# An adaLN transformer block on one core: the order of the work ahead of the first attention scores is changed

**Profile.** One profiled execution on the slowest core, in us unless ns is written; L12 is line 12 of the kernel. 1 busy time (PEld: TensorE's weight loads), 2 busy tenths in 40 slices (PEclk: granted clock), 3 DMA queues, 4 the chain that ended last, 5 costly groups with the idle time before them and its releaser, 6 DMA issues. The chain is left out here.

```text
span 907.6 us, 13997 instructions
## 1 busy us (share of the span) xinstructions
PE 876.4 (97%) x4138; PEld 722.0 (80%) x4138; DVE 766.7 (84%) x1013; ACT 694.3 (76%) x1678; POOL 546.2 (60%) x468
## 2 busy tenths in 40 slices
PE   5989999999999999999999999999999998899998
PEld 4768888888888888788888888878888776678887
DVE  4899898989888988988898889888988997978555
ACT  3788888888888888888888888878788787563342
POOL 2557665766585757566757565756676587752222
PEclk9999999999999999999999999999999999999999
DMA  9010001000100001000100010001000000000001
GB/s 276 21 47 12 1 1 36 13 1 1 35 12 0 0 9 38 0 0 1 46 0 0 2 46 0 0 1 46 0 0 0 1 1 0 1 1 7 19 23 47
DMA packets 18568, 16.99 MB, mean 19 GB/s; under 512 B 3536, under 2 KB 17744, under 8 KB 18512
## 3 DMA queue, kind: packets, MB, share of 16 engines
q1 hardware_dynamic: 18512, 16.40, 5.8%
HBM read 14.30 MB, written 2.10 MB: 18 GB/s over the span
## 5 line engine op out<-in xcount | busy, mean ns | idle before, releaser
L766 PE MATMUL score<-qk 128*128 128x512 f32 x1536 | 404.6, 399 | 9.9 <-POOL qk L398 5.9
L1082 DVE TENSOR_REDUCE nmax<-score 128x1 f32<-128x1024 f32 x256 | 311.7, 1218 | 84.7 <-PE score L766 81.9
L766 PEld LDWEIGHTS score<-qk 128*128 128x128 f32 x1536 | 281.3, 189 | 74.0 <-ACT prob L632 9.4
L632 ACT ACTIVATE prob<-score,nmax 128x1024 f32<-128x1024 f32 x256 | 283.7, 1108 | 55.5 <-DVE nmax L1082 54.8
L1093 DVE SCALAR_TENSOR_TENSOR psumw<-prob,rz,psumw 128x1024 f32<-128x1024 f32 x224 | 315.3, 1408 | 0.2
L398 POOL TENSOR_TENSOR qk<-praw,qk 128x512 fp32r<-128x512 f32 x124 | 196.4, 1584 | 190.6 <-ACT qk L533 190.6
L410 POOL TENSOR_TENSOR attn<-attn,ysc 128x256 f32<-128x256 f32 x248 | 239.7, 969 | 69.0 <-ACT ysc L560 59.2
L530 ACT ACTIVATE praw<-proj 128x512 f32<-128x512 f32 x126 | 75.6, 600 | 63.9 <-PE proj L735 62.1
L560 ACT ACTIVATE ysc<-ybank,colsum 128x256 f32<-128x256 f32 x242 | 100.5, 469 | 10.2 <-POOL attn L410 7.7
L735 PE MATMUL proj<-hTh,wqkh 128*128 128x512 f32 x252 | 99.7, 395 | 0.2 <-ACT praw L530 0.2
L735 PE MATMUL proj<-hTh,wqkl 128*128 128x512 f32 x252 | 98.8, 392 | 0.0
(11 more groups left out here) (160 smaller groups left out, 1052.2 us busy)
## 6 DMA issues: line engine op xcount, KB each, us to landing
wraw<-in_L_attn_w_qkv SPq DMA_DIRECT2D x24, 256.0 KB, 2.9
x<-in_L_attn_x SPq DMA_DIRECT2D x4, 512.0 KB, 7.8
woraw<-in_L_attn_w_o SPq DMA_DIRECT2D x8, 256.0 KB, 2.6
out<-attn SPq DMA_DIRECT2D x16, 128.0 KB, 1.7
prob<-in_L_wmod SPq DMA_DIRECT2D x2, 512.0 KB, 6.7
wdraw<-in_L_ffn_wq_down SPq DMA_DIRECT2D x1, 704.0 KB, 4.5
attn<-in_L_ffn_wq_gate SPq DMA_DIRECT2D x1, 640.0 KB, 8.2
attn<-in_L_ffn_wq_up SPq DMA_DIRECT2D x1, 640.0 KB, 5.5
```

What stands on the lines that cost most here:

```text
L632: nc.scalar.activation(prob[:, t % 4, :], score[t % 2][:, :, :], ACT.Exp, bias=nmax[:, t % 4:t % 4 + 1], scale=1.0, accum_out=zsum[:, t % ...
L766: last = nc.tensor.matmul(score[buf][:, h, :], st[:, tile], mov[:, h * BANK:(h + 1) * BANK], start=n == 0, stop=n == 2)
L1082: nc.vector.tensor_reduce(nmax[:, t % 4:t % 4 + 1], score[t % 2][:, :, :], AX.XY, ALU.max, negate=True).then_inc(max_done, 1)
```

**Starting point.**

| | before |
|---|---|
| median of three runs | 907.82 us |
| profiled execution | 909.46 us, span 907.6 us |
| TensorE busy (PE) | 876.4 us, 97% |
| VectorE busy (DVE) | 766.7 us, 84% |
| ScalarE busy (ACT) | 694.3 us, 76% |
| GpSimd busy (POOL) | 546.2 us, 60% |
| TensorE busy, 0 to 10 us | 2.12 us |
| TensorE busy, 10 to 20 us | 7.16 us |
| first score matmul starts | 31.89 us |

**Task.**

```python
mod = (silu(c) @ wmod).reshape(2, 6, 1, -1)
sa, ca, ga, sb, cb, gb = (mod[:, i] for i in range(6))
ga = (2 * (ga >= 0) - 1) * maximum(abs(ga), 0.25)
gb = (2 * (gb >= 0) - 1) * maximum(abs(gb), 0.25)
h = layernorm(x) * (1 + ca) + sa
q, k, v = split_heads(h @ w_qkv)
x = x + ga * (softmax(q @ k.T / sqrt(128)) @ v) @ w_o
h = layernorm(x) * (1 + cb) + sb
gate, up = h @ Wg.T, h @ Wu.T          # Wg = (wq_gate - 128) * s_gate[:, None], Wu alike
x = x + gb * ((silu(gate) * up) @ Wd.T)
```

**Change tried.** The loads are issued in another order: `c`, the first modulation's weights, x block 0 in two halves, the q and k weights, then x blocks 1 to 3, the v weights and the second modulation's weights, which go into a buffer of their own. Norm block 0 is normalised, transposed and modulated ahead of the statistics and the rest of block 1, and its projections (q block 0, k block 0) come first; the groups are now done in the order 0, 2, 3, 1, and the scores of the first four steps wait for three of them. Norm block 2 moves into the first pair's steps 0 to 3, block 3 to steps 1 to 5, the second modulation to step 5, and the first gate and three FFN transposes to later steps. A small exponential on ScalarE stands ahead of the fourth group. The declarations of `exp_set`, `x_in0b` and `wv_in` are left out.

```diff
...
@@ -172,7 +173,7 @@
         colsum = sb("colsum", [P, UNITS, QT])
 
 
-        wmod = prob[:, 0:3, :].rearrange("p a n -> p (a n)").rearrange("p (c n) -> p c n", c=DC)
+        wmod = [m.rearrange("p (c n) -> p c n", c=DC) for m in (prob[:, 0, :], psumw[:, 1, :])]
         gtmp = wraw[:, 0:2, :, :].rearrange("p w c n -> p (w c n)")
         htmp = [attn[:, NT - TB:NT, :].rearrange("p (a t) d -> p a (t d)", a=2),
                 gtmp.rearrange("p (a n) -> p a n", a=2)]
@@ -204,9 +205,10 @@
 
 
         x_in = [sem(f"x_in{i}") for i in range(NB)]
+        x_in0b = sem("x_in0b")
         c_in, ffnw_in = sem("c_in"), sem("ffnw_in")
         wmod_in = [sem(f"wmod_in{m}") for m in range(2)] + [sem("wmodg_in")]
-        wqkv_in, wo_in = sem("wqkv_in"), sem("wo_in")
+        wqkv_in, wv_in, wo_in = sem("wqkv_in"), sem("wv_in"), sem("wo_in")
         stored = sem("stored")
         const_done, pool_chain, dve_chain = sem("const_done"), sem("pool_chain"), sem("dve_chain")
         siluc_done, scbc_done, mod_mm, gate_mm, gate_read, mod_done = (sem(n) for n in (
@@ -266,14 +268,18 @@
         ffn_banks += [("dn", k, min(2, HF - k), P) for k in range(0, HF, 2)] + [("dn", HF, 1, P)]
 
 
-        FFN_AT = dict(enumerate((4, 6, 7, 9, 11, 12, 14, 16, 22, 24)))
+        FFN_AT = dict(enumerate((6, 7, 8, 9, 11, 12, 14, 16, 22, 24)))
         FFN_OF = {t: k for k, t in FFN_AT.items()}
         FFN_Y = 2 * -(-GU // 4)
-        GATE_AT = (3, 5)
+        GATE_AT = (4, 5)
         assert len(ffn_banks) == len(FFN_AT) and DC == 2
 
 
-        HT_AT = {2: 0, 3: 1}
+        FIRST = (0, 2, 3, 1)
+
+        HT_AT = {2: (2, 0), 3: (2, 1), 4: (3, 0), 5: (3, 1)}
+
+        MOD_AT = 5
 
         GUARD_AT = (4, 6, 8, 10)
 
@@ -310,26 +316,31 @@
             def load_wo(p):
                 sp.dma_start(woraw[:, :, :], wo_v[:, bass.ds(p * 2, 2), :]).then_inc(wo_in, 16)
 
-            def load_x(n):
-                sp.dma_start(x[:, n * TB:(n + 1) * TB, :], x_v[:, n * TB:(n + 1) * TB, :])\
-                  .then_inc(x_in[n], 16)
-
-            def load_wmod(kind, n, signal):
-                cols = slice(kind * D, (kind + n) * D)
-                sp.dma_start(wmod[:, :, cols], wmod_v[:, :, cols]).then_inc(signal, 16)
+            def load_x(n, tiles=TB, first=0, signal=None):
+                at = slice(n * TB + first, n * TB + first + tiles)
+                sp.dma_start(x[:, at, :], x_v[:, at, :]).then_inc(signal or x_in[n], 16)
+
+            def load_wmod(m):
+                sp.dma_start(wmod[m], wmod_v[:, :, 3 * m * D:(3 * m + 2) * D]).then_inc(wmod_in[m], 16)
+
+            def load_first(w, signal):
+                sp.dma_start(wraw[:, w, :, :], qkv_v[w, :, :, 0:2 * DH]).then_inc(signal, 16)
 
             wmod_v = wmod_d.rearrange("(c p) n -> p c n", p=P)
-            load_x(0)
             with nc.allow_non_contiguous_dma(reason="a few hundred words, once"):
                 for c in range(DC):
                     sp.dma_start(cT[:, c, :], c_d[:, c * P:(c + 1) * P].rearrange("b p -> p b"))\
                       .then_inc(c_in, 16)
-            load_wmod(0, 2, wmod_in[0])
+            load_wmod(0)
+            load_x(0, 2)
+            load_x(0, 2, 2, x_in0b)
+            for w in range(2):
+                load_first(w, wqkv_in)
             load_x(1)
-            load_qkv(0)
-            load_wmod(3, 2, wmod_in[1])
             load_x(2)
             load_x(3)
+            load_first(2, wv_in)
+            load_wmod(1)
             for n, kind in enumerate((2, 5)):
                 sp.dma_start(wgate[:, n, :, :], wmod_v[:, :, kind * D:(kind + 1) * D]).then_inc(wmod_in[2], 16)
 
@@ -428,9 +439,12 @@
                   .then_inc(rstd_done, 1)
 
             rstd_block(0, 0)
+
+            pool.wait_ge(xn_done, TB)
+            split_wqk(0, 0)
             rstd_block(0, 1)
-            for a in range(2):
-                split_wqk(0, a)
+            pool.wait_ge(xn_done, 2 * TB)
+            split_wqk(0, 1)
             rstd_block(0, 2)
             rstd_block(0, 3)
 
@@ -498,7 +512,7 @@
             nc.scalar.activation(siluc[:, :, :], cT[:, :, :], ACT.Silu).then_inc(siluc_done, 1)
 
             def split_wqk(p, a):
-                act.wait_ge(wqkv_in, p * 48 + 48)
+                act.wait_ge(wqkv_in, p * 48 + 32)
                 nc.scalar.activation(wqkh[a][:, :, :, :], wraw[:, 0:2, :, a * DH:(a + 1) * DH], ACT.Copy)\
                   .then_inc(wqk_hi, 1)
 
@@ -518,32 +532,35 @@
                                                 scale=modc[:, 2 * m + 1, c, b:b + 1])
                 last.then_inc(hT_hi, 1)
 
-            def proj_out(n, par, g, bank=proj):
+            def proj_out(n, par, g, bank=proj, buf=None):
 
                 w, blk = g // 2, g % 2
+                buf = blk if buf is None else buf
                 act.wait_ge(proj_mm, n + 1)
 
                 if not isinstance(n, int) or n >= 6:
                     act.wait_ge(proj_lo, n - 5)
                 elif n >= 2:
                     act.wait_ge(first_lo, n - 1)
-                nc.scalar.activation(praw[:, g % 2, :], bank[:, :], ACT.Copy, scale=1.0 if w else SCALE)\
+                nc.scalar.activation(praw[:, buf, :], bank[:, :], ACT.Copy, scale=1.0 if w else SCALE)\
                   .then_inc(proj_read, 1)
                 act.wait_ge(proj_read, n + 1)
-                nc.scalar.activation(qk[:, par, 2 * w, blk * BANK:(blk + 1) * BANK], praw[:, g % 2, :],
+                nc.scalar.activation(qk[:, par, 2 * w, blk * BANK:(blk + 1) * BANK], praw[:, buf, :],
                                      ACT.Copy).then_inc(proj_hi, 1)
 
             def hT_blocks(m, n):
                 for c in range(DC):
                     hT_block(m, n, c)
 
-            for a in range(2):
-                split_wqk(0, a)
-            for n in range(2):
-                hT_blocks(0, n)
-            for g in range(4):
-                proj_out(g, 0, g, (proj, misc)[g % 2])
-            hT_blocks(0, 2)
+            split_wqk(0, 0)
+            hT_blocks(0, 0)
+            split_wqk(0, 1)
+            for n, g in enumerate(FIRST):
+                if n in (1, 2):
+                    hT_block(0, 1, n - 1)
+                if n == 3:
+                    nc.scalar.activation(exp_set[:, :], siluc[:, 0, 0:1], ACT.Exp)
+                proj_out(n, 0, g, (proj, misc)[n % 2], n % 2)
 
             def y_scale(n, i, b, sums, bank=None):
 
@@ -584,7 +601,7 @@
                             nc.scalar.activation(gates[:, n, :, :], ybank[n][:, :], ACT.Copy)\
                               .then_inc(gate_read, 1)
                     if first and t in HT_AT:
-                        hT_block(0, NB - 1, HT_AT[t])
+                        hT_block(0, *HT_AT[t])
                     if first and FFN_OF.get(t - 1, 0) >= FFN_Y:
                         k = FFN_OF[t - 1]
                         rows, cols, hi, _ = ffn_views(ffn_banks[k])
@@ -683,13 +700,14 @@
 
                 pe.wait_ge(wmod_in[m], 16)
                 if m:
-                    pe.wait_ge(mod_done, 1)
-                for n, kind in enumerate((3 * m, 3 * m + 1)):
+
+                    pe.wait_ge(hT_hi, NB * DC)
+                for n in range(2):
                     for c2 in range(DC):
                         at = (n * DC + c2) * B
                         for c in range(DC):
                             last = nc.tensor.matmul(misc[:, at:at + B],
-                                                    wmod[:, c, kind * D + c2 * P:kind * D + (c2 + 1) * P],
+                                                    wmod[m][:, c, n * D + c2 * P:n * D + (c2 + 1) * P],
                                                     siluc[:, c, :], start=c == 0, stop=c == DC - 1)
                 last.then_inc(mod_mm, 1)
 
@@ -740,21 +758,19 @@
             modulation(0)
             pe.wait_ge(const_done, 1)
             transpose_xn(0, 0)
-            transpose_xn(0, 1)
-            modulation(1)
-
+
+            pe.wait_ge(wqk_lo, 1)
+            for n, g in enumerate(FIRST):
+                if n == 1:
+                    transpose_xn(0, 1)
+                    pe.wait_ge(mod_done, 1)
+                for half in range(2):
+                    if n in (0, 2):
+
+                        pe.wait_ge(hT_lo, n + half + 1)
+                    run_proj(n, 0, g, half, (proj, misc)[n % 2], max(n - 1, 0))
             pe.wait_ge(wqk_lo, 2)
-            for g in range(4):
-                if g < 2:
-
-                    pe.wait_ge(hT_lo, (g + 1) * DC)
-                if g == 1:
-                    pe.wait_ge(mod_done, 2)
-                for half in range(2):
-                    run_proj(g, 0, g, half, (proj, misc)[g % 2], max(g - 1, 0))
             run_proj(4, 1, 0, 0, read=3)
-            pe.wait_ge(proj_read, 4)
-            transpose_xn(0, 2)
 
             def run_scores(t, par, buf):
 
@@ -802,8 +818,11 @@
                 last.then_inc(sums_mm, 1)
 
             def run_wvT(p, first):
-                pe.wait_ge(wqkv_in, p * 48 + 48)
```

(64 more changed lines are left out.)

**After the run.** Slower: a run takes 0.62% more time than it did.

The changed kernel takes 914.88 us (median of five executions, 913.78 to 915.92). The kernel before took 909.78 us beside it (906.55 to 911.13); the ratio is 1.0062, with a 95% interval of 1.0038 to 1.0086. The forecast was 904.9 us, with 908.8 us at the upper end of its range. The kernel before was run 19 and 13 times more for the experiments, with medians of 907.28 and 907.95 us; against those the changed kernel's 914.88 us is about 0.8% slower.

What follows compares the result with a forecast made beforehand. TensorE was taken to set the pace once the head pairs run; first score about 3 us earlier, 4.5 us work added, 4 to 4.5 us idle filled or removed: about 3 us gained, 904.9 us, range 902.4 to 908.8.

Steps and rivals of the forecast that it cites:

- The first scores: End of the prologue: first score matmul at 28.3 or 30.1 us instead of 31.89, so 2 to 3.5 us earlier.
- the last nine matmuls: Last projection matmuls before the scores: scores at 28.3 us at the fast pace, 30.1 us if 0.43 us apart.
- 4 to 4.5 us of idle time filled: TensorE, mostly 30 to 50 us: idle time filled or removed, set against 4.5 us of work added.
- the table load: ScalarE, first pair: 1.28 us leaves the path of the first exponential, helping to shorten the steps.
- the long split: VectorE, first pair: its one split of 3.71 us should meet less of GpSimd's work and become shorter.
- GpSimd's interference: VectorE's split of 3.71 us should meet less of it, as GpSimd starts its weights earlier; no separate gain given.
- The slow clock: Prologue pauses keep TensorE slow for all 27 projection matmuls and into the scores: 3 us lost.
- The forecast's adverse case: Slow TensorE in prologue and scores, step 5's modulation not absorbed: 910.5 us; chance 0.16 of slower by over 0.3%.
- The second modulation: 3.41 us of TensorE work moved from before the first score to step 5, where idle time should absorb most.

Runs made afterwards that it cites:

- run 19: Not a label but a count: the unchanged kernel before was run 19 times more for the experiments, median 907.28 us.

**Why the prediction was wrong.**

**The main cause.** The two later norm blocks were normalised in steps 0 and 1 of the first pair, behind the row maxima on VectorE. The blocks' transposes stand in TensorE's list ahead of the scores of step 2, so TensorE waited 2.57 us for block 3 in step 1; before the change it waited 0.69 us there. With block 2 normalised in front of step 0 again, and block 3 in step 0, the kernel took 909.07 us, a ratio to before of 1.0016 instead of 1.0062, and steps 0 to 3 took 9.74 us instead of 14.24 (8.88 before the change). With the second modulation left out in both, the same move was worth 6.4 us (913.19 to 906.81 us). And the old kernel with only the late norm blocks, and the gate and FFN transposes that go with them, took 913.60 us, a ratio of 1.0068: that placement as a whole makes as large a loss by itself. The last run doesn't price the wait alone, since in its trace the scores are only 1.00 us later than before the change at step 15, and 2.57 us at step 23.

**The first scores: the lead was right, the exact time in part luck.** The forecast was 28.3 us with the last nine matmuls at the fast pace of TensorE and 30.1 us with them at the slow one; the scores started at 28.29 us, 3.60 us earlier than before. But the nine began at 25.04 us, about 1 us earlier than the forecast had it, and six of them went at the slow pace of 0.43 us. The same prologue at the fast pace throughout started the scores at 26.94 to 27.08 us in three other kernels' traces. The lead was real, and the step that failed is behind it.

**"4 to 4.5 us of idle time filled": wrong, and the step that failed.** The sum took TensorE's 1.47 and 2.24 us of idle time in 30 to 50 us as room for the moved work, provided that the steps became shorter. They became longer: TensorE's idle time in 30 to 40 us rose from 1.47 to 3.05 us. In 40 to 50 us it fell from 2.24 to 1.32 us, at a mean granted clock of 0.86. The two things that were to shorten the steps did come: the table load moved from 35.57 to 26.52 us, off the first exponential's path, and the long split took 0.68 us. They weren't enough. TensorE's idle time was no free room but waits for other engines: before the change, 0.29 and 0.69 us for VectorE and 0.47 us for ScalarE in 30 to 40 us, and 2.09 us for ScalarE in 40 to 50 us. VectorE was busy 9.15 of the 10 us in 30 to 40, which the forecast had in its rows and didn't use. A normalisation of 1.4 us moved from a place where VectorE waits into its fullest stretch is on the path.

**GpSimd's interference: seen, put on the wrong side.** The forecast counted on less of it, as the one split that had taken 3.71 us would miss GpSimd's work. It did, at 0.68 us. But GpSimd, which now started its weights 7 us earlier, met the normalisations instead, which the scores wait for: 1.88 and 2.67 us instead of 1.38. With GpSimd held back until both were done they took 1.38 us each, and the kernel 910.80 us, a ratio of 1.0028. The Trainium skill, "SBUF — State Buffer", section "SBUF: two separate sides", says that VectorE and GpSimd share one pair of ports, and that a VectorE instruction in a mode that uses two ports and one of GpSimd shut each other out of it for a whole instruction. The longer durations beside GpSimd fit that; no run here looks at the port itself, or at the mode of these instructions.

**The slow clock: named for the wrong place.** The forecast's adverse case was a slow pace in the prologue and the first scores. The granted clock did fall there, to 0.50 in 26 to 28 us, and that cost some 1.2 us: in the profiled execution with block 2 back the clock held, and the scores started at 27.08 us. The larger fall followed the wait in step 1: 0.50 from 36 to 42 us, so that step 2 to step 3 took 4.69 us. With ten extra matmuls in the wait the clock stayed at 1.00 and that took 2.52 us, but the kernel still took 912.54 us, a ratio of 1.0055 whose interval (1.0033 to 1.0077) holds the changed kernel's 1.0062; steps 0 to 3 took 13.02 us instead of 14.24, against 8.88 before. The clock is a follow-on of the wait, not the main cause. Whether it costs the end anything stays open: by the medians the extra matmuls gained 2.3 us, by the ratios 0.6 us. The Trainium skill, "TensorE: Matmul & The Clock Gate", section "Part 1: The HAM clock gate", has the clock at one of two levels by how busy the engine has just been; the windows that were wholly at one level agree, with 1.00 (2.4 GHz) and 0.50 (1.2 GHz). That the level follows how busy the engine was shows in this wait and in its filling, but not in every fall: with GpSimd held back, one came in a stretch of 12 us in which TensorE was busy 11.9 us.

**The second modulation: the smaller loss.** The forecast took 3.41 us for it, its time in the old prologue, and expected it to be mostly absorbed in step 5. At the full clock its 16 matmuls took 1.84 us, but almost none was absorbed: step 5 to step 6 took 5.69 us with it and 3.81 without. Left out alone (the second layer norm then takes the first's shift and scale) it gave 913.19 us, a ratio of 1.0061, no gain that the ratios show; left out with norm block 2 back in its place it was worth 909.07 - 906.81 = 2.3 us, with intervals that overlap.

**Why the loss wasn't made up.** From 60 to 100 us VectorE is busy 39.1 of 40 us in both kernels. From 20 to 60 us it was busy 32.17 us before and 27.17 us after, so it had little room to make that up; that this is why the loss stays is argued, not shown. The forecast had TensorE set the pace as soon as the pairs were under way, and VectorE's full windows speak against that for the first pair. A second loss comes later. From step 16 to step 23 the kernel before takes 21.25 us; the changed kernel takes 23.49 us, and so do all six variants of the experiments, with 23.45 to 23.49 us. That is 2.2 of the 4.0 us by which the changed kernel's scores are later from step 23 on. These seven kernels share the later transposes of block 2, the later halves of the norm blocks on ScalarE and VectorE, the later first gate and the later FFN transposes, also where block 2 is normalised in its old place. No run undoes those alone, so which of them costs this, and whether every execution of the kernel before has the shorter time, is open.

**What stays open.** With norm block 2 back and the second modulation left out, the first scores start at 28.07 us, 3.8 us earlier than before, and the kernel takes 906.81 us, a ratio of 0.9995 (0.9979 to 1.0010). Its steps keep about 2.8 us of that lead in the one trace, but the medians show none. Executions of this one kernel part by up to 5.4 us, and they part with the granted clock: the four with a mean of 0.998 took 905.33 to 906.20 us, the one with 0.992 took 910.71 us. Why the clock falls in some executions and not in others is open.

**What to carry to other kernels.**

Starting the main loop early is worth only what the engine that sets the pace of its first steps does earlier; look at each engine's busy time in that stretch, and at what the idle engine waits for, not only at the engine which sets the pace later. Work deferred from a prologue into the loop's first steps should go on an engine with idle time there, and its consumer must not stand ahead of the next step's work in an in-order list. A preparation that nobody needs for some time (here GpSimd's weights) shouldn't start beside work that the path needs.

**What the runs showed of the hardware.**

The same four normalisations of 128x256 took 1.38 us with GpSimd idle and 1.79 to 3.32 us in steps 0 and 1 beside its conversion of weights and the split behind it, so an operation's time from one place of the list isn't its time in another. The granted clock of TensorE fell to 0.50 after waits of 2.57 and 3.17 us in step 1, and stayed at 1.00 when ten unused matmuls filled one; behind a wait of 1.74 us in another kernel it stayed at 1.00 too. A wait wasn't needed for a fall: with GpSimd held back until the norm blocks were done, the clock stood at 0.63 and 0.52 in 52 to 54 and 54 to 56 us. TensorE was busy 11.9 of the 12 us from 44 to 56 us; the fall came behind the second modulation's 16 matmuls of 128x2, in one step's scores. The 16 small matmuls of a modulation took 3.41 us in the prologue and 1.84 us in step 5. And the column of the granted clock isn't the whole story at a kernel's start: it says 1.00 for 20 to 30 us of the kernel before, while matmuls of 512 columns started 0.43 us apart (24.37 and 24.80 us), the pace that they have later at 0.50.
